# A vision tower on one core: RoPE projections and placing in four 64x64 tiles, weight preparation moved

## The edit

In the RoPE stage the weights are kept as one 64x64 block for each half of the partitions. Each projection and each placing is issued as four matmuls of 64 rows by 64 columns on 164 moving columns, one in each quarter of TensorE. The two images of a pair get a bank each; in a bank lie q, k and the rotary parts of one image of each pair, and v has a bank of its own. GpSimd hands the images over in natural order, and the scoring's order and `mix`'s addressing follow. The constants are laid out to match.

Beside this, the first expert stage's `prepare` moves from block 5 of the patch stage to block 6, behind the unfolding copies of the last block. The second expert stage's `prepare` moves from block 6 into the first expert stage, in four pieces, and five pieces of that stage's layer norm arithmetic move to earlier steps.

```diff
--- before.py
+++ after.py
@@ -45,8 +45,6 @@
 NBLOCK = L + (PW - 1) // SW
 MULTIPLY_IN, SCALE_IN = (2, 3), (4, 5)
 RING = 3
-
-PREPARE_IN = 5, 6
 AHEAD = 3
 
 
@@ -64,10 +62,10 @@
     rope = np.zeros((2, 2, 2, D - ROPE0, L), np.float32)
     place = np.zeros((2, 2, 2, D - ROPE0, 2, D), np.float32)
     for r in range(D - ROPE0):
-        rope[:, 0, :, r], rope[:, 1, :, r] = cos[:, r // 2], sin[:, r // 2]
-        for s in (0, 1):
-            place[:, 0, s, r, s, ROPE0 + r] = 1.0
-            place[:, 1, s, r, s, ROPE0 + r + 1 - 2 * (r % 2)] = 1.0 - 2.0 * (r % 2)
+        rope[:, :, 0, r], rope[:, :, 1, r] = cos[:, r // 2], sin[:, r // 2]
+        for i in (0, 1):
+            place[:, i, 0, r, i, ROPE0 + r] = 1.0
+            place[:, i, 1, r, i, ROPE0 + r + 1 - 2 * (r % 2)] = 1.0 - 2.0 * (r % 2)
     out = {
         "c_ident": np.eye(128, dtype=np.float32),
         "c_relu_mask": relu_mask,
@@ -180,7 +178,7 @@
         xn = [[sb(f"xn{i}{p}", [L, G * D]) for p in range(3)] for i in (0, 1)]
         norm = []
         for i in range(4):
-            norm.append(LayerNorm(sem, f"ln{i}", shared, xn[i % 2], i % 2 == 0, norm[-1] if i else None, (6, 10, NG) if i % 2 else (NG // 2, 3 * NG // 4, NG)))
+            norm.append(LayerNorm(sem, f"ln{i}", shared, xn[i % 2], i == 0, norm[-1] if i else None, (6, 10, NG) if i % 2 else (NG // 2, 3 * NG // 4, NG)))
 
 
 
@@ -500,8 +498,9 @@
                     attn[i].put(dve, k, banks[6 + i])
             if u in SCALE_IN:
                 go(scale, 3)
-            if u in PREPARE_IN:
-                moe[PREPARE_IN.index(u)].prepare(dve)
+            if u == NU - 2:
+
+                go(moe[0].prepare(dve))
         go(following.scale(dve, 1))
         yield
         store(NU - 1)
@@ -650,14 +649,17 @@
     comp = sb("sa_comp", [D, 2, D])
     comp_t = sb("sa_comp_t", [D, 2, D])
     heads = sb("sa_heads", [D, 3, D])
-    W.w = sb("sa_w", [128, 4, 128])
-    W.place = sb("sa_place", [128, 128])
+
+    W.w = sb("sa_w", [128, 3, D])
+    W.wv = sb("sa_wv", [128, 128])
+    W.place = sb("sa_place", [128, 2, D])
     W.rope = sb("sa_rope", [128, L])
     W.bias = sb("sa_bias", [L, L])
     loaded, cleared, in_bank, placed = sem("sa_loaded"), sem("sa_cleared"), sem("sa_in_bank"), sem("sa_placed")
 
     def clear(pool):
-        pool.memset(W.w[:], 0.0).then_inc(cleared, 1)
+        for t in (W.w, W.wv):
+            pool.memset(t[:], 0.0).then_inc(cleared, 1)
 
     def load(eng):
         for i, n in enumerate(("L1_attn_Wq_comp", "L1_attn_Wkv_comp")):
@@ -668,7 +670,7 @@
             eng.dma_start(heads[:, i, ROPE0:D], A[n]).then_inc(loaded, 16)
         eng.dma_start(heads[:, 2, :], A["L1_attn_Wv"]).then_inc(loaded, 16)
         eng.dma_start(W.rope[:], A["c_rope"]).then_inc(loaded, 16)
-        eng.dma_start(W.place[:], A["c_place"]).then_inc(loaded, 16)
+        eng.dma_start(W.place[:].rearrange("p i d -> p (i d)"), A["c_place"]).then_inc(loaded, 16)
         eng.dma_start(W.bias[:], A["c_causal_bias"]).then_inc(loaded, 16)
 
     def multiply(pe, k, bank):
@@ -689,15 +691,15 @@
         if k == 0:
             dve.tensor_copy(comp_t[:], bank[0:D, 0:2 * D].rearrange("p (i d) -> p i d", d=D)).then_inc(placed, 1)
             return
-        dve.wait_ge(cleared, 1)
+        dve.wait_ge(cleared, 2)
         for s in (0, 1):
             rows, cols = slice(s * D, (s + 1) * D), slice(s * D, (s + 1) * D)
             for i in (0, 1):
-                dve.tensor_copy(W.w[rows, i, s * D:s * D + ROPE0], bank[rows, D * i:D * i + ROPE0]).then_inc(placed, 1)
+                dve.tensor_copy(W.w[rows, i, 0:ROPE0], bank[rows, D * i:D * i + ROPE0]).then_inc(placed, 1)
                 for a in (0, 1):
-                    at = D * i + (2 * a + s) * (D - ROPE0)
+                    at = (2 * i + a) * (D - ROPE0)
                     dve.tensor_copy(W.w[rows, 2, at:at + D - ROPE0], bank[rows, D * i + ROPE0:D * i + D]).then_inc(placed, 1)
-            dve.tensor_copy(W.w[rows, 3, cols], bank[rows, 2 * D:3 * D]).then_inc(placed, 1)
+            dve.tensor_copy(W.wv[rows, cols], bank[rows, 2 * D:3 * D]).then_inc(placed, 1)
 
     W.clear, W.load, W.multiply, W.put = clear, load, multiply, place
     W.placed, W.n_placed = placed, 15
@@ -913,8 +915,8 @@
 
     w, rope, bias = W.w, W.rope, W.bias
     xt = [sb(f"sa_xt{p}", [128, HALF]) for p in (0, 1)]
-    turned = sb("sa_turned", [128, NPAIR, L])
-    qk = [sb(f"sa_qk{p}", [128, 2, HALF]) for p in (0, 1)]
+    turned = sb("sa_turned", [128, 2, 2, L])
+    qk = [sb(f"sa_qk{p}", [128, 2, 2, HALF // 2]) for p in (0, 1)]
     masked = [sb(f"sa_masked{p}", [L, G, L]) for p in (0, 1)]
     top = sb("sa_top", [L, G])
     low = [sb(f"sa_low{p}", [L, G]) for p in (0, 1)]
@@ -925,8 +927,8 @@
     unused = sb("sa_unused", [L, 1])
 
 
-    xo_bank, rv_bank = psum[:, 0, :], psum[:, 1, :]
-    qk_bank, p_bank = psum[:, 2:4, 0:HALF], psum[0:L, 4:6, 0:HALF]
+    xo_bank, v_bank = psum[:, 0, :], psum[:, 1, :]
+    qkr_bank, p_bank = psum[:, 2:4, 0:3 * HALF // 2].rearrange("p s (i c) -> p s i c", i=3), psum[0:L, 4:6, 0:HALF]
     s_bank = psum[0:L, 6:8, :].rearrange("p s (j c) -> p (s j) c", c=128)[:, :, 0:L]
 
     normed = mine.normed
@@ -971,12 +973,12 @@
         def copy_qk(g):
             act.wait_ge(qk_done, g + 1)
             wait(act, scored, g - 1)
-            act.activation(qk[g % 2][:], qk_bank, ACT.Copy).then_inc(qk_ready, 1)
+            act.activation(qk[g % 2][:], qkr_bank[:, :, 0:2, :], ACT.Copy).then_inc(qk_ready, 1)
 
         def copy_v(g):
             act.wait_ge(v_done, g + 1)
             wait(act, mixed, g - 3)
-            act.activation(v[g % 4][0:L, :], rv_bank[0:L, :], ACT.Copy).then_inc(v_ready, 1)
+            act.activation(v[g % 4][0:L, :], v_bank[0:L, :], ACT.Copy).then_inc(v_ready, 1)
 
         def copy_p(g):
             act.wait_ge(p_turned, g + 1)
@@ -1025,35 +1027,45 @@
             mm.then_inc(x_turned, 1)
 
         def project(g):
-            x = xt[g % 2][:]
             pe.wait_ge(x_ready, g + 1)
             wait(pe, qk_ready, g)
-            for i in (0, 1):
-                pe.matmul(qk_bank[:, i, :], w[:, i, :], x, start=True, stop=False)
-            wait(pe, v_ready, g)
-            pe.matmul(rv_bank[:, 0:HALF], w[:, 2, :], x, start=True, stop=True).then_inc(r_done, 1)
+
+            for i in (2, 0, 1):
+                for s in (0, 1):
+                    rows = slice(s * D, (s + 1) * D)
+                    for c in (0, 1):
+
+                        at = c ^ s if i == 2 else c
+                        mm = pe.matmul(qkr_bank[at * D:(at + 1) * D, s, i, :], w[rows, i, :], xt[g % 2][rows, c * HALF // 2:(c + 1) * HALF // 2],
+                                       start=(i != 1), stop=(i == 2))
+            mm.then_inc(r_done, 1)
 
         def place(g):
             pe.wait_ge(r_turned, g + 1)
             for i in (0, 1):
-                rows = slice(i * D, (i + 1) * D)
-                mm = pe.matmul(qk_bank[:, i, :], W.place[rows, :], turned[rows].rearrange("p j l -> p (j l)"), start=False, stop=True)
+                for p in (0, 1):
+                    rows = slice(p * D, (p + 1) * D)
+                    for s in (0, 1):
+                        c = p ^ s
+                        mm = pe.matmul(qkr_bank[c * D:(c + 1) * D, s, i, :], W.place[rows, i, :], turned[rows, s, :, :].rearrange("p j l -> p (j l)"),
+                                       start=False, stop=(i == 1))
             mm.then_inc(qk_done, 1)
 
         def project_v(g):
-            pe.wait_ge(r_turned, g + 1)
+            wait(pe, v_ready, g)
             for j in range(NPAIR):
-                mm = pe.matmul(rv_bank[0:L, 128 * j:128 * j + 128], xt[g % 2][:, L * j:L * j + L], w[:, 3, :], start=True, stop=True)
+                mm = pe.matmul(v_bank[0:L, 128 * j:128 * j + 128], xt[g % 2][:, L * j:L * j + L], W.wv[:], start=True, stop=True)
             mm.then_inc(v_done, 1)
 
         def score(g):
             pe.wait_ge(qk_ready, g + 1)
             wait(pe, biased, g)
-            for j in range(NPAIR):
+            for j in range(2):
                 at = slice(L * j, L * j + L)
                 for s in (0, 1):
-                    rows = slice(s * D, (s + 1) * D)
-                    mm = pe.matmul(s_bank[:, NPAIR * s + j, :], qk[g % 2][rows, 0, at], qk[g % 2][rows, 1, at], start=True, stop=True)
+                    for c in (0, 1):
+                        rows = slice(c * D, (c + 1) * D)
+                        mm = pe.matmul(s_bank[:, NPAIR * c + 2 * j + s, :], qk[g % 2][rows, s, 0, at], qk[g % 2][rows, s, 1, at], start=True, stop=True)
             mm.then_inc(scored, 1)
 
         def turn_p(g):
@@ -1065,10 +1077,6 @@
             for b in range(G):
                 mm = pe.transpose(p_bank[:, b // NPAIR, L * (b % NPAIR):L * (b % NPAIR) + L], prob[g % 2][:, b, :], ident[0:L, 0:L])
             mm.then_inc(p_turned, 1)
-
-        def image(b):
-            at = 128 * (b % NPAIR) + D * (b // NPAIR)
```

(17 more changed lines are left out.)

## The program it belongs to

```python
h = gelu(unfold(x, 64 rows, 25 wide, step 12) @ weight + bias)   # (128, 82, 64)
h = h + relu_attention(layernorm(h))            # causal, divided by the row number
h = h + moe(layernorm(h), 6 experts, top 2)     # three linear layers each
h = h + rope_attention(layernorm(h))            # below
h = h + moe(layernorm(h), 8 experts, top 2)     # two linear layers, gelu; adds its tokens too

def rope_attention(x):
    c_q, c_kv = x @ Wq_comp, x @ Wkv_comp
    q = concat(c_q @ Wqc, rope(c_q @ Wqr))      # 48 and 16 features
    k = concat(c_kv @ Wkc, rope(c_kv @ Wkr))
    v = c_kv @ Wv
    wei = softmax(causal(q @ k.T * 64 ** -0.5))
    return wei @ v
```

## Where the time went without the edit

| what | before |
|---|---|
| measured time, median of 3 | 628.49 us |
| profiled execution, its own time | 626.84 us |
| its span in the profile | 625.0 us |
| mean granted TensorE clock | 0.979 |
| PE busy, of the span | 562.6 us (90%) |
| DVE busy | 499.6 us (80%) |
| ACT busy | 296.7 us (47%) |
| RoPE stage, 6 groups from 394.07 to 432.25 us: PE, DVE, ACT busy | 38.18, 32.14, 30.61 of 38.18 us |
| one step of the RoPE stage on the chain, from 394.07 us: L1032, L1034, L1082, L1040, L1046, L1056, L1066, L1024 | 1.14, 0.55, 1.16, 0.75, 1.03, 0.75, 0.70, 0.28 us |

### Its profile

How to read it: one execution, slowest core, us unless ns; L and a number is a source line. 1 busy time by engine, 2 the same in 40 slices (tenths; PEclk the granted TensorE clock), 3 DMA queues, 4 the chain that set the end, 5 groups by cost and what they waited for, 6 DMA issues and landing times.

```text
span 625.0 us, 17361 instructions
## 1 busy us (share of the span) xinstructions
PE 562.6 (90%) x6783; PEld 357.0 (57%) x6783; DVE 499.6 (80%) x1499; ACT 296.7 (47%) x750; POOL 139.7 (22%) x148
## 2 busy tenths in 40 slices
PE   0899999979999788989999888999998899999993
PEld 0895575536998634444444336777777445555541
DVE  2757788977787888888888764889889999998973
ACT  0010000003444366766767646888787455555551
POOL 1000000425557321024100323223512211321000
PEclk9999999979999989998999999999999899999998
DMA  8999988000000000000000000000000001011111
GB/s 271 410 309 350 337 285 301 17 1 1 3 2 3 1 2 2 3 1 1 2 2 2 2 2 1 2 2 2 1 2 2 3 18 23 20 23 24 23 26 29
DMA packets 29390, 39.21 MB, mean 63 GB/s; under 512 B 20476, under 2 KB 20860, under 8 KB 29308
## 3 DMA queue, kind: packets, MB, share of 16 engines
q1 hardware_dynamic: 27508, 36.90, 18.0%
q10 hardware_dynamic: 1800, 1.20, 1.0%
HBM read 35.40 MB, written 2.69 MB: 61 GB/s over the span
## 4 chain that ended last, share of the span: by engine, by line
PE 68%; DVE 23%; issue 5%; DMA 2%; ACT 1%; POOL 0%; DVEq 0%; SPq 0%; ACTq 0%; POOLq 0%
PE bank L426 16%; PE bank L1623 8%; PE bank L1661 5%; DVE m_hm L1922 5%; PE bank L1663 4%; PE bank L1032 3%; PE bank L1046 2%; PE bank L1685 2%; PE bank L1082 2%; PE bank L1635 2%; PE bank L823 2%; DMA image<-in_x_dram 2%; PE bank L1040 2%; PE bank L809 2%; PE bank L1056 2%
## 5 line engine op out<-in xcount | busy, mean ns | idle before, releaser
L592 POOL TENSOR_TENSOR centred<-h,mean 82x512 f32<-82x512 f32 x64 | 67.1, 1049 | 412.2 <-DVE rstd L575 234.5
L426 PE MATMUL bank<-cols,tok_weight 64*64 64x328 f32 (+1 forms) x1800 | 117.4, 417 | 22.5 <-DVE cols L470 20.5
L1485 ACT ACTIVATE m_h<-bank,m_b 128x656 f32<-128x656 f32 x112 | 90.4, 808 | 83.3 <-PE bank L1623 82.1
L426 PEld LDWEIGHTS bank<-cols,tok_weight 64*64 64x64 f32 x1800 | 76.3, 137 | 59.1 <-issue 21.2
L1922 DVE TENSOR_TENSOR m_hm<-bank,m_h 128x656 f32<-128x656 f32 x112 | 93.9, 838 | 19.9 <-PE bank L1635 17.5
L1623 PE MATMUL bank<-m_xt,m_w 64*64 64x328 f32 x896 | 90.6, 467 | 0.0
L469 DVE COPY cols<-image 128x1992 f32<-128x1992 f32 x32 | 62.0, 1952 | 19.7 <-DMA image<-in_x_dram 17.6
L1661 PE MATMUL bank<-m_hm,m_wo 64*64 64x328 f32 x512 | 48.6, 448 | 2.4 <-DVE m_osb L1929 1.7
L403 ACT ACTIVATE tok_fm<-bank,tok_bias 128x328 f32<-128x328 f32 x16 | 7.7, 531 | 86.1 <-PE bank L426 86.1
L991 ACT ACTIVATE sa_prob<-sa_masked,sa_low 82x82 f32<-82x82 f32 x128 | 44.6, 350 | 8.0 <-DVE sa_low L1136 8.0
L1663 PE MATMUL bank<-m_hm,m_wo 128*64 128x328 f32 x192 | 37.1, 465 | 11.6 <-DVE m_hm L1922 10.5
(11 more groups left out here) (186 smaller groups left out, 1004.3 us busy)
## 6 DMA issues: line engine op xcount, KB each, us to landing
image<-in_x_dram SPq DMA_DIRECT2D x32, 1000.0 KB, 9.5
out_dram<-m_fin SPq DMA_DIRECT2D x16, 164.0 KB
tok_weight<-in_L_tok_weight_dram ACTq DMA_DIRECT2D x2, 400.0 KB, 8.5
m_bo_raw<-in_L_ffn_expert_b_dram SPq DMA_DIRECT2D x18, 1.5 KB
m_w<-in_L_ffn_w_dram SPq DMA_DIRECT2D x2, 128.0 KB
m_sel_raw<-c_sel_dram SPq DMA_DIRECT2D x1, 256.0 KB
m_w<-in_L_ffn_expert_w_dram SPq DMA_DIRECT2D x2, 96.0 KB
m_wo<-in_L_ffn_expert_w_dram SPq DMA_DIRECT2D x4, 48.0 KB
```

The lines of the kernel that those rows point to most:

```text
L426: return pe.matmul(sum_bank[u % 2][s][t * D:(t + 1) * D, L * j0:L * j1], weight[s * R:(s + 1) * R, c, :], cols[u % 2][s * R:(s + 1) * R, c ...
L592: pool.tensor_tensor(self.centred[:], slots(self.h, g), mean.broadcast_to([L, G, D]), ALU.subtract).then_inc(self.shifted, 1)
L1485: act.activation(h1[n % RING][:], h1_bank, ACT.Gelu if last else ACT.Relu, bias=W.b1[:, k:k + 1]).then_inc(h1_ready, 1)
```

## Forecast, written ahead of the run

VectorE was taken to hold the end of the patch path, both engines to be tight in the first expert stage, TensorE to bound the RoPE stage. 628.5 - 7 + 2 - 6.5 = 617 us, range 610.5 to 624.

## Measured

The edit saved 2.4% of the run time.

The kernel after takes 613.34 us (median of four executions, 611.27 to 614.97) against 628.52 us before: ratio 0.9763, 95% interval 0.9731 to 0.9795. The profiled execution took 614.07 us, its span is 612.3 us (before 626.84 and 625.0 us).

A forecast was written before the change was run, and what follows sets the result against it.

The forecast's parts named there:

- The main cause, a stall of TensorE in the patch stage: Patch stage: moving the preparation behind the last block's unfolding copies takes back 5.3 us idle and most of 2.7 us low clock: about -7.
- the 7.4 of the forecast: Patch stage: the last block's unfolding copies on VectorE end about 7.4 us earlier, just in time.
- The second cause, in the RoPE stage: RoPE stage: TensorE has no gap, so tiled projections and placing save 0.4 us a group, -6.5 us for 16 groups.
- 47 ns for each small instruction: RoPE stage: tiled instructions keep the scoring's pace, 24 for the projections in 1.13 us and 16 for the placing in 0.75 us.
- 0.1 us more for entering the tiles: RoPE stage: entering tiles adds some 0.1 us to the tiled projections and placing of a group.
- The term for the second preparation: First expert stage: VectorE and TensorE are both tight; half of some 4 us of added small operations reaches the path: +2.

## Review

### Why the prediction was right, and which of its steps missed

The forecast was 617 us and faster, in a range of 610.5 to 624. Measured were 613.3 us, and 613.6 us when the whole change ran again. The terms of the sum, -7, +2 and -6.5, are -11.5 us together; the profiles show -7.8, about +1 and -5.7, 12.7 us less in all. The two medians are 15.2 us apart, since the profiled execution of the kernel before was faster than its median and that of the kernel after slower; these last 2.5 us belong to the executions and to no term of the forecast.

**The main cause, a stall of TensorE in the patch stage: right, -7 forecast, -7.8 measured.** VectorE had made the first expert stage's small tables ahead of the unfolding copies of the last block, from 114.10 to 121.5 us. TensorE stood idle for 5.3 us, from 124 us until 129.30 us, and the granted clock of 124 to 140 us was 0.79 in the mean, part of it at the lower of the two levels, 1.2 and 2.4 GHz. After the move behind those copies TensorE is busy for all of these 16 us at a clock of 1.00, and the stage ends at 141.0 us instead of 148.8. The copies end at 122.95 us in place of 129.24, 6.3 us earlier and not the 7.4 of the forecast: the last small one took 1.04 us instead of 0.18. With 1.2 us of slack this cost nothing. With this move and the new place of the second preparation alone, the patch stage was 7.9 us shorter; with only the RoPE stage changed, the gap and the clock of 0.79 were there again.

**The second cause, in the RoPE stage: right in its mechanism and nearly in its size, -6.5 forecast, -5.7 measured.** The forecast was that what leaves TensorE's work in a step leaves the time, as TensorE has no gap there. It has one of 0.06 us now, and the step fell from 6.36 to 5.89 us, where -0.4 us was forecast. The cause is the turn-taking of four 64x64 tiles. With the same twelve projection matmuls issued tile after tile they took 1.98 us in place of 1.00, and the kernel 627.1 us; with the two row halves one after the other 1.32 us and 617.4 us. Halving the columns alone does not do it: tile after tile is slower than the 1.69 us of the full-array projections of the kernel before.

**Two sizes inside that sum were off and cancelled, which is luck.** I took 47 ns for each small instruction, from the scoring, and so 1.13 us for the projections, and 0.1 us more for entering the tiles; they took 1.00 us in all, 42 ns an instruction. What leaving the tiles costs had no term. The mixing behind the projections rose from 1.16 to 1.36 us with a gap of 0.06 us. The mixing also waits for ScalarE's copy of the turned group. With a slower projection, behind which that copy was long done, it stayed at 1.32 us, so 0.16 us of this belongs to the passage to the full array. In the trace the weights of the mixing begin to load only when the tiles are done, after 0.33 us without a load (0.23 us in the two runs with another order of the projections). In the kernel before they began 0.43 us ahead of the end of the projections. That is what the Trainium skill, TensorEngine Tiling (Array Packing), Key Properties, states: a change of the tiling mode drains TensorE. The trace agrees, and puts the price of this one change at 0.16 us.

**The end of the RoPE stage gave some back.** Sixteen steps of 0.47 us would be 7.5 us, and 5.7 were measured. When the last groups run out, TensorE waits for the softmax, and the granted clock falls. Busy time of the engines in two stretches of the kernel after, the granted clock third from the end, and below them the same passage in the kernel before:

```profile
450.00:465.00 15.00, 13.49 (x189) 12.12 (x188) 14.05 (x40) 12.26 (x56) 6.58 (x6) 0.96 0.01 2
465.00:480.00 15.00, 13.29 (x99) 8.04 (x101) 12.77 (x40) 5.87 (x12) 2.08 (x2) 0.50 0.01 2
480.00:495.00 15.00, 12.65 (x124) 7.16 (x124) 14.23 (x43) 6.68 (x13) 2.08 (x2) 0.77 0.00 1
```

Fifteen microseconds went at half the clock; the kernel before had 0.77 in the mean. The last mixing took 2.43 us there instead of 1.36. The sum had no term for this. That the clock is the whole difference of 1.8 us is argued and not shown by a run.

**The term for the second preparation was too large: +2 forecast, about +1 measured.** I had taken some 4 us of added VectorE work, of which half reaches the path. VectorE got 3.3 us more to do in the first expert stage. TensorE's waits for its products there rose from 10.5 to 13.1 us, and its whole idle time in the stage from 16.7 to 18.0 us; with the pieces taken out again it was 17.1. The length of the stage, 155.8 and 154.5 us in two profiles and 155.0 before, hardly shows this, since the clock moves it by as much. What that move was for was not in the forecast at all: with both preparations in block 6 of the patches, the last but one, the kernel took 620.4 us in place of 613.3. There they hold up VectorE's stores of the last two blocks by 4.4 and 5.0 us, TensorE waits 5.4 us for the first mask of the next stage, and the clock falls to 0.74 in the 10 us after.

**Left open.** The moved preparation alone gave a ratio of 0.9947 and the RoPE stage alone 0.9902, together 0.985; the whole gave 0.9763 and 0.977, some 5 us more. Most of this is the clock: TensorE falls to the lower level for some microseconds in the passages between stages, and how long differs from one execution to the next. One kernel, with the preparation moved alone, took from 620.0 us at a mean granted clock of 0.983 to 627.0 us at 0.963. Read off at one clock of 0.98, by a line through each kernel's executions, the parts save an estimated 13.0 us together and the whole 14.2. Why the parts alone met longer falls than the whole isn't settled. Nor is it told apart whether taking turns helps because matmuls of different tiles overlap or because weights load beside them, nor whether the last step, from 55 to 42 ns an instruction, comes of the other row half or of the other PSUM bank, which change together here.

### What to carry to other kernels

Look at what stands on a helper engine just ahead of the work that feeds the busiest engine, and count the clock with the gap: here a gap of 5.3 us cost 7.8 us, since the clock was low for a while after it. Work that is moved off such a place needs a place with slack of its own: the next slot of the same stage had slack for one preparation and not for two, and the second one there took back 7 us. With small matmuls, order them so that consecutive ones fall into different tiles (1.00 us against 1.98 for the same twelve), and don't pass between tiled and full-array work more often than needed: the one passage priced here cost 0.16 us.

### What the runs showed of the hardware

VectorE and GpSimd held each other up. In the kernel before, the first preparation's bf16 cast of 128x64 took 0.94 us, while GpSimd's layer norm ran beside it, and the same cast 0.20 us in the second preparation, with no layer norm beside it:

```profile
114.49 0.94 DVE L1286 CAST m_bo_part<-m_bo_raw 128x64 bf16<-128x64 f32 x1
...
133.06 0.20 DVE L1286 CAST m_bo_part<-m_bo_raw 128x64 bf16<-128x64 f32 x1
```

The ten operations of a preparation took 7.4 us in the one and 2.9 us in the other. At 2.9 us the first would have left 0.8 of the 5.3 us of idle time, an estimate; so the stall in the patches seems to be made by the order and by this contention together. No run took GpSimd's work away. In the kernel after it is GpSimd that waits, while VectorE unfolds:

```profile
114.46 8.46 POOL L591 TENSOR_TENSOR centred<-h,mean 82x512 f32<-82x512 f32 x1 [112.18 <-DVE rstd L574]
123.00 1.04 POOL L594 TENSOR_TENSOR xn<-centred,rstd 82x512 f32<-82x512 f32 x1
124.19 1.04 POOL L591 TENSOR_TENSOR centred<-h,mean 82x512 f32<-82x512 f32 x1
```

One subtraction lasted 8.46 us, the span of the four unfolding copies, and 1.04 us right after. The Trainium skill, SBUF — State Buffer, "SBUF: two separate sides", says that the two engines share a pair of ports under an exclusive lock, which GpSimd or a VectorE operation in a two-port mode or with two inputs in SBUF holds for a whole instruction. The trace agrees, but 8.46 us is the length of four copies and not of one: between them GpSimd didn't get in.

TensorE's tiled float32 instructions of 164 columns went at 42 ns with four tiles in turn, 55 ns with two, and 82 ns within one tile, in runs of 24. The kernel before already had a longer run of them with four tiles in turn, in the chain of its first patch block, at a granted clock of 1.00:

```profile
25.21 4.68 PE bank L426 x128
```

That is 37 ns an instruction, and nearer to the 42 ns than the scoring's 47 ns, which the forecast went by.
